# Last experts' two layers alternated, and one unread matmul less ahead of the counts

## What was changed

In the last group, the first layer of the experts is scheduled two experts ahead of the second layer. The first layer of expert e+2 and the second layer of expert e are issued by one function, `both`, which alternates their matmuls one by one. A third `hT` buffer goes with it, and the relu's wait follows the number of buffers. Behind the last logits, one unread matmul is issued in place of two.

```diff
--- before.py
+++ after.py
@@ -181,8 +181,11 @@
             out += [(b, "one_hot", g), (b, "dispatch", (g, 0)), (b, "dispatch", (g, 1)), (b, "gated", g)]
         out.append((b + 1, "expert_h", (g, 0)))
         for e in range(EXPERTS):
-            if e + 1 < EXPERTS:
-                out.append((b + 3 + 2 * e, "expert_h", (g, e + 1)))
+            ahead = e + 1 if g < MOE_GROUPS - 1 else e + 2
+            if g == MOE_GROUPS - 1 and e == 0:
+                out.append((b + 2, "expert_h", (g, 1)))
+            if ahead < EXPERTS:
+                out.append((b + 3 + 2 * e, "expert_h", (g, ahead)))
             out.append((b + 2 + 2 * e + (g == MOE_GROUPS - 1), "expert_o", (g, e)))
         b += 2 * EXPERTS + 2
         out.append((b, "send_back", g))
@@ -379,7 +382,7 @@
         slot_out = sb("slot_out", [P, 2 * MT], U32)
         einT = sb("einT", [P, SLOTS])
         x1T = einT[:, 0:QUERIES]
-        hT = [sb(f"hT{i}", [P, FC, CAP]) for i in range(2)]
+        hT = [sb(f"hT{i}", [P, FC, CAP]) for i in range(3)]
 
         back2 = sb("back2", [P, MT, C])
         ein = back2[:, 0:ST, :]
@@ -782,11 +785,11 @@
                         nc.scalar.activation(gatedT[0:CAP, arg, :], turn_bank((name, arg))[0:CAP, 0:BT * P], ACT.Copy).then_inc(empty["scalar"], 1)
                     if name == "expert_h":
                         act.wait_ge(turn_made, TURN[(name, arg)] + 1)
-                        if arg[0] * EXPERTS + arg[1] >= 2:
-
-                            e = arg[0] * EXPERTS + arg[1] - 2
+                        if arg[0] * EXPERTS + arg[1] >= len(hT):
+
+                            e = arg[0] * EXPERTS + arg[1] - len(hT)
                             act.wait_ge(turn_made, TURN[("expert_o", (e // EXPERTS, e % EXPERTS))] + 1)
-                        nc.scalar.activation(hT[arg[1] % 2][:, :, :], turn_bank((name, arg))[:, 0:FC * CAP].rearrange("p (f t) -> p f t", f=FC),
+                        nc.scalar.activation(hT[(arg[0] * EXPERTS + arg[1]) % len(hT)][:, :, :], turn_bank((name, arg))[:, 0:FC * CAP].rearrange("p (f t) -> p f t", f=FC),
                                              ACT.Relu).then_inc(empty["scalar"], 1)
 
         @block.vector
@@ -1208,6 +1211,30 @@
             pe.wait_ge(s_const_v, 2)
             pe.wait_ge(maxT_kept, AHEAD)
 
+            def hidden(bank, g, e, f):
+
+                return nc.tensor.matmul(bank[:, f * CAP:(f + 1) * CAP], wi[:, e, f * P:(f + 1) * P],
+                                        einT[:, e * CAP:(e + 1) * CAP], start=True, stop=True)
+
+            def expert_row(bank, g, e, f):
+
+                return nc.tensor.matmul(bank[0:CAP, 0:C], hT[(g * EXPERTS + e) % len(hT)][:, f, :], wo2[:, e, f, :],
+                                        start=(f == 0), stop=(f == FC - 1))
+
+            def both(g, e_hidden, e_row):
+
+                take_bank(pe, ("expert_h", (g, e_hidden)))
+                take_bank(pe, ("expert_o", (g, e_row)))
+                h_bank, o_bank = turn_bank(("expert_h", (g, e_hidden))), turn_bank(("expert_o", (g, e_row)))
+                pe.wait_ge(empty["scalar"], emptied(inputs_from(g, e_hidden)))
+                pe.wait_ge(empty["scalar"], emptied(TURN[("expert_h", (g, e_row))]))
+                for f in range(FC):
+                    h = hidden(h_bank, g, e_hidden, f)
+                    if f == FC - 1:
+                        h.then_inc(turn_made, 1)
+                    o = expert_row(o_bank, g, e_row, f)
+                o.then_inc(turn_made, 1)
+
             def keep_busy(n):
 
                 for _ in range(n):
@@ -1218,6 +1245,11 @@
                 if t == ("x1_turn", SUPERS - 1):
                     keep_busy(2)
                 if name not in CONSUMER:
+                    return
+                if name == "expert_h" and arg[0] == MOE_GROUPS - 1 and arg[1] >= 2:
+                    both(arg[0], arg[1], arg[1] - 2)
+                    return
+                if name == "expert_o" and arg[0] == MOE_GROUPS - 1 and arg[1] < EXPERTS - 2:
                     return
                 take_bank(pe, t)
                 bank = turn_bank(t)
@@ -1283,13 +1315,12 @@
                     pe.wait_ge(empty["scalar"], emptied(inputs_from(g, e)))
                     pe.wait_ge(s_ffw, 32)
                     for f in range(FC):
-                        ins = nc.tensor.matmul(bank[:, f * CAP:(f + 1) * CAP], wi[:, e, f * P:(f + 1) * P],
-                                               einT[:, e * CAP:(e + 1) * CAP], start=True, stop=True)
+                        ins = hidden(bank, g, e, f)
                 if name == "expert_o":
                     g, e = arg
                     pe.wait_ge(empty["scalar"], emptied(TURN[("expert_h", arg)]))
                     for f in range(FC):
-                        ins = nc.tensor.matmul(bank[0:CAP, 0:C], hT[e % 2][:, f, :], wo2[:, e, f, :], start=(f == 0), stop=(f == FC - 1))
+                        ins = expert_row(bank, g, e, f)
                 ins.then_inc(turn_made, 1)
 
             for b in range(LAST + 1):
@@ -1311,7 +1342,7 @@
                 for t in TASKS[b]:
                     task(*t)
                     if t == ("logits", SUPERS - 1):
-                        keep_busy(2)
+                        keep_busy(1)
                     if t == ("count", MOE_GROUPS - 1):
                         keep_busy(3)
```

## What the kernel has to compute

```python
router_probs = jax.nn.softmax(jnp.einsum('gth,he->gte', x, w_router), axis=-1)
gate, idx = jax.lax.top_k(router_probs, 2)                   # 8 experts
mask = jax.nn.one_hot(idx, 8)
mask_kt = jnp.swapaxes(mask, 1, 2).reshape(2, 2 * 1024, 8)
pos = jnp.cumsum(mask_kt, axis=1) * mask_kt - 1.0            # the counts
...
disp_k = jax.nn.one_hot(pos, 80) * mask[..., None]           # 80 slots per expert
expert_in = jnp.einsum('gtec,gth->egch', dispatch, x)
h = jax.nn.relu(jnp.einsum('egch,ehf->egcf', expert_in, wi)) # 128 -> 512
expert_out = jnp.einsum('egcf,efh->egch', h, wo)             # 512 -> 128
y = jnp.einsum('gtec,egch->gth', combine, expert_out)
```

## Baseline

| | before |
|---|---|
| time, median of 3 runs | 569.22 us (568.72 to 569.61) |
| profiled execution, its own time | 568.89 us |
| its span in the trace | 567.1 us |
| mean granted TensorE clock | 0.969 |
| PE busy | 515.9 us (91%), 3413 instructions |
| PEld (weight loads) busy | 218.6 us (39%) |
| DVE busy | 439.3 us (77%) |
| ACT busy | 351.3 us (62%) |
| POOL busy | 63.2 us (11%) |

### Its profile

The page is one execution under the profiler, slowest core; times in us unless marked ns, Lnnn a source line. Parts: engine busy times, 40 slices in busy tenths (PEclk is TensorE's granted clock), DMA queues, the critical chain, the costliest instruction groups (busy, mean ns, idle before and its releaser), DMA issues.

```text
span 567.1 us, 10250 instructions
## 1 busy us (share of the span) xinstructions
PE 515.9 (91%) x3413; PEld 218.6 (39%) x3459; DVE 439.3 (77%) x1299; ACT 351.3 (62%) x727; POOL 63.2 (11%) x64
## 2 busy tenths in 40 slices
PE   4969999989999999899999999999999999979990
PEld 2523343334333334233455443333233232244980
DVE  3799999998988989789777779989889852547525
ACT  0624566666777756577756657667777779934242
POOL 9400000000000000271000045000000000000040
PEclk9968999999999999899999999999999999998995
DMA  3357998100000300011000026000000000000033
GB/s 90 110 165 176 270 245 219 25 1 2 2 1 2 86 2 2 10 53 38 2 2 13 2 42 46 2 2 0 2 2 2 1 2 10 19 11 0 13 40 47
DMA packets 26009, 24.88 MB, mean 44 GB/s; under 512 B 3042, under 2 KB 23268, under 8 KB 25956
## 3 DMA queue, kind: packets, MB, share of 16 engines
q1 hardware_dynamic: 21876, 20.42, 13.6%
q0 software_dynamic: 1280, 2.62, 3.9%
q10 hardware_dynamic: 2800, 1.18, 0.8%
HBM read 16.81 MB, written 7.28 MB: 42 GB/s over the span
## 4 chain that ended last, share of the span: by engine, by line
issue 54%; PE 31%; DVE 8%; ACT 2%; DMA 2%; POOL 2%; SPq 0%; POOLq 0%; ACTq 0%; DVEq 0%
PE acc L1189 9%; PE ring L1152 7%; PE ring L1172 6%; DVE unused L862 3%; PE ms L1152 2%; DVE part_max L857 2%; PE ring L1292 1%; DMA back<-exp_out,slot_out 1%; PE ring L1176 1%; POOL back L652 1%; PE ring L1286 1%; ACT probs L722 1%; DMA wo<-in_L_attn_W_dkv 1%; DVE part_max L862 1%; POOL res L662 1%
## 5 line engine op out<-in xcount | busy, mean ns | idle before, releaser
L722 ACT ACTIVATE probs<-ring 128x512 f32<-128x512 f32 (+3 forms) x560 | 268.2, 536 | 127.5 <-PE ring L1176 68.2
L857 DVE TENSOR_REDUCE part_max<-ring 128x1 f32<-128x512 f32 x302 | 201.2, 686 | 31.5 <-PE ring L1152 29.2
L1172 PE MATMUL ring<-qT,kT 128*128 128x512 bf16 (+3 forms) x594 | 196.8, 347 | 4.8 <-ACT probs L722 4.2
L1152 PE MATMUL ring<-kT,qT 126*128 126x512 bf16 (+3 forms) x489 | 170.0, 360 | 10.0 <-DVE part_max L862 4.6
L1189 PE MATMUL acc<-probs,v 128*9 128x512 f32 (+3 forms) x1280 | 147.7, 533 | 1.8 <-ACT yT L733 0.9
L1152 PEld LDWEIGHTS ring<-kT,qT 126*128 126x128 bf16 x489 | 47.2, 98 | 128.3 <-DVE part_max L857 60.5
L862 DVE CUSTOM_DVE_ANT_0 unused<-ring,causal 128x128 bf16<-128x128 f32 (+3 forms) x187 | 87.4, 483 | 6.3 <-PE ring L1152 5.2
L1172 PEld LDWEIGHTS ring<-qT,kT 128*128 128x128 bf16 x640 | 61.3, 98 | 56.3 <-ACT probs L720 15.7
L857 DVE TENSOR_REDUCE part_max<-ms 128x1 f32<-128x512 f32 x82 | 56.3, 687 | 5.8 <-PE ms L1152 4.9
L1176 PE MATMUL ring<-later,ident 128*128 128x128 bf16 x256 | 54.6, 218 | 0.7 <-issue 0.2
L1152 PE MATMUL ms<-kT,qT 126*128 126x512 bf16 (+3 forms) x151 | 52.2, 346 | 1.7 <-DVE part_max L857 0.8
(11 more groups left out here) (192 smaller groups left out, 369.2 us busy)
## 6 DMA issues: line engine op xcount, KB each, us to landing
kT<-parts_k SPq DMA_DIRECT2D x18, 192.0 KB
qT<-parts_q SPq DMA_DIRECT2D x18, 192.0 KB
wi<-in_L_ffn_wi SPq DMA_DIRECT2D x1, 2048.0 KB, 12.2
parts_k<-wi SPq DMA_DIRECT2D x3, 384.0 KB, 3.7
parts_q<-wi SPq DMA_DIRECT2D x3, 384.0 KB, 4.7
kT<-parts_k SPq DMA_DIRECT2D x12, 96.0 KB
qT<-parts_q SPq DMA_DIRECT2D x12, 96.0 KB
x<-in_L_attn_x ACTq DMA_DIRECT2D x4, 256.0 KB, 4.4
```

What stands on the lines that cost most here:

```text
L722: nc.scalar.activation(probs[:, at, 0:width], ring[:, bank, 0:width], ACT.Exp).then_inc(exp_done, 1)
L857: nc.vector.tensor_reduce(dst, BANKS[ITEM_BANK[i]][:, :], AX.X, ALU.max).then_inc(sc_used, 1)
L1152: nc.tensor.matmul(BANKS[ITEM_BANK[i]][:, 0:w], qT[s % 2][0:MROW, head, qt * P:(qt + 1) * P], kT[0:MROW, head, c * QUERIES:c * QUERIES + w ...
L1172: ins = nc.tensor.matmul(bank[:, 0:QUERIES - off], kT[:, head, j * P:(j + 1) * P], qT[s % 2][:, head, off:QUERIES], start=True, stop=True, ...
```

## Measured

New time over old: 0.9962, so close to no change.

| | before | after |
|---|---|---|
| time, median of 22 runs each | 569.29 us | 566.61 us |
| ratio of the times | | 0.9962 (95%: 0.9943 to 0.998) |
| profiled execution, its own time | 568.89 us | 564.81 us |
| its span | 567.1 us | 563.0 us |
| mean granted clock | 0.969 | 0.971 |

What follows compares the result with a forecast made beforehand. The prediction took one serial chain, from last routing choice through counts, dispatch, experts, store and gather to normalization, to bound the kernel: 569.2 - 1.4 (unread matmul) - 1.0 (alternation) = 566.8 us, range 565.8 to 568.5.

Steps and rivals of the forecast that it cites:

- both terms of the forecast: Last group: 1.4 us from one unread matmul less ahead of the count, 1.0 us from alternating the expert layers.
- the count waited for unread work, and would start when its mask is ready: Behind the last logits: PE free at about 511.9, so the count starts near 512.3, 1.4 us earlier.
- nearly all of it reaches the dispatch: Count to dispatch: three unread matmuls end near 516.6, as the first one-hot is ready, keeping nearly all of 1.4 us.
- the forecast's own moments: Between logits and dispatch: full clock back at about 514.7, first count starting near 512.3.
- the 1.0 us of the sum: Experts: alternating the layers saves 0.04 us, four times in each of six pairs, 1.0 us.
- a cheap step: Experts: an instruction meeting only 80-column work, one in four in the order h, h, o, o, 0.04 us saved each.
- The strongest way to the other side: Clock stays at half well into dispatch, several wide matmuls cost twice as much: about 570.4 us; chance of slower 0.09.
- Its milder form: Ahead of dispatch: the clock comes late but before dispatch, and the gain shrinks to some 0.6 us.
- the tail moves as a whole: After the experts: store and gather start when the last expert is copied, so the tail shifts with it.

## Afterwards

### Why the prediction was right in the time and in the main cause, and where two of its steps missed

The time was forecast at 566.8 us and measured at 566.61 us, 0.38% below the kernel before (0.2 to 0.57%). That the two meet within 0.2 us is luck: the gain is only known as 1.1 to 3.2 us, and both terms of the forecast, 1.4 us and 1.0 us, are above what the traces show, 1.21 and 0.63 us.

**The main cause is that one unread matmul (one whose result nobody reads, there to keep PE busy) no longer stands ahead of the counts; the alternation gives about half as much.** Between the last logits and the first dispatch the trace went from 9.66 to 8.45 us, 1.21 us less; the kernel before with this edit alone has 8.47 us. (One more trace with a single unread matmul ahead has 7.46 us, as its clock fell later: 1.21 us is the size at these moments of the clock.) Between the first expert's matmul and the first transposed gate it went from 13.87 to 13.24 us, 0.63 us less; the alternation alone gives the same 13.24 us, and over eight traces the five with it have 13.23 or 13.24 and the three without it 13.87 to 13.90. With 0.08 us from the dispatch these make 1.92 us of the 2.2 us (1.1 to 3.2) by which the time fell. That each edit does its part is shown by the stretches; the times of the two kernels with one edit each (0.9991 and 1.0 of the kernel before, within 0.25%) are too rough to show it.

**That the count waited for unread work, and would start when its mask is ready, was right.** In the kernel before the mask was ready at 512.11 us and the count started at 513.67, when two unread matmuls at half clock were through. After, 0.15 us lie between mask and count. With three unread matmuls ahead the count started 3.2 us after its mask, and the dispatch came 2.44 us later than with one. The count came 1.57 us nearer to the logits, forecast as 1.4.

**That nearly all of it reaches the dispatch was the first miss.** The step said that the three unread matmuls behind the count would begin at half clock and, if the clock rose at the same moment as before, end just when the first one-hot (the matrix that the dispatch reads) is ready. The clock rose later: 7.0 us behind the first logits, where it had been 6.3 us in the kernel before, and so 3.3 us after the count's start, where the forecast's own moments, 514.7 and 512.3, make 2.4 us. The unread matmuls took 3.99 us (2.85 in the kernel before) and ended about 0.4 us after the first one-hot could have been used; count to dispatch grew from 4.41 to 4.77 us. With one unread matmul fewer behind the count it was 4.35 us, and PE waited 0.74 us for the one-hot; with three, but the clock back 1.2 us after the count's start, a further trace has 4.36 us. The two errors, 1.57 for 1.4 and 0.36 given back, leave 1.2 us for 1.4.

**The alternation was mis-sized: 0.63 us for the 1.0 us of the sum.** The mechanism is right: with the first layer still two experts ahead, but the two layers in blocks of four matmuls, the stretch went back to 13.90 us and the pair of layers to 1.73 us. The size of a cheap step is right too: from start to start, an instruction of the experts takes about 0.072 us where an 80-column load meets an 80-column matmul and 0.11 us elsewhere, 0.039 us less, forecast as 0.04. What was wrong is how many are new. The forecast counted four cheap steps in each of six pairs, 24 in all, but an 80-column load already met an 80-column matmul at each change from the first layer to the second, seven times. The traces have as many steps of 0.072 us as such changes: 7 in the kernel before, 24 in the changed one, 6 with the layers in blocks. So 17 are new, and 17 x 0.039 = 0.66 us, close to the 0.63 us measured.

**The strongest way to the other side, a clock that stays at half well into the dispatch, did not come.** Its milder form, a clock that comes back late but before the dispatch, did, and took the 0.36 us above. In the changed kernel the clock was back 1.4 us ahead of the dispatch. With no unread matmul ahead of the count PE idled some 2 us there, the clock came back only 0.4 us ahead of the dispatch, which ran 0.5 us later than with one, and the time shows no gain over the kernel before (1.0001, 0.9971 to 1.003). Whether the missing matmul made the clock so late is open: in that trace the clock was still at full speed through the logits, ahead of anything that this edit changes. The first unread matmul ahead of the count hides behind DVE's work on the mask; the second doesn't.

**That the tail moves as a whole was right within its own scatter.** From the first transposed gate to the end the kernel before shows 26.42 us and the changed one 25.97; five further traces with full clock in the blend have 25.94 to 26.57 us. These differences and the 1.73 us ahead of the logits, 1.46 of them from a half-clock stretch in the attention of the kernel before, are the rest of the 4.1 us by which the spans differ. Nothing in the traces ties them to the change.

### What to carry to other kernels

Unread work that is there to keep the clock up is free only until the next real input is ready; compare the end of the last unread instruction with the moment that the input became ready, at the clock that the trace shows there, and count it again behind any step that moves. Where two kinds of matmul have their long side in different places, the weight load in one and the streaming in the other, alternate them, but count only the meetings of short with short that were not there before. When single runs scatter by more than the gain, cut both traces at the same few events and compare stretches.

### What the runs showed of the hardware that was not expected

The granted clock doesn't fall and rise at the same place in the work. It fell 0.5 us ahead of the last logits in the kernel before (back 6.8 us later), 0.9 us behind their start in the kernel with the layers in blocks (back 3.4 us later), 1.7 us behind their start with no unread matmul ahead (back 6.8 us later). With one unread matmul ahead of the count and three behind it, the way from logits to dispatch took 8.45 and 8.47 us in two traces and 7.46 us in a third; PE's work there is the same, and the moments of the clock differ.

The same happens in attention. In four of the eight traces the clock stands at half for 3.4 us somewhere between 231 and 240 us (231.4 to 234.8 us in the kernel before), and 40 attention steps there take 32.5 to 33.3 us; in the other four, at full clock, they take 31.8 us. Kernels with the alternation and without it are among both.

It can also hit the blend near the end, the matmuls that combine the experts' rows for half of the group's tokens. All traces have an idle PE for about 1 us ahead of it; in one of eight the clock fell about 2 us into the blend, which then took 11.97 us in place of 7.38 and made that execution some 3 us longer. These are sources of the scatter of the times, 566.83 to 572.86 us for the kernel before; how much of it is due to them was not measured.
